# Spreading output chunks, the last group's sum and its last projection units over steps 25 to 29 of a cross-attention block

**Profile.** How to read it: one execution, slowest core, us unless ns; L and a number is a source line. 1 busy time by engine, 2 the same in 40 slices (tenths; PEclk the granted TensorE clock), 3 DMA queues, 4 the chain that set the end, 5 groups by cost and what they waited for, 6 DMA issues and landing times.

```text
span 188.5 us, 6822 instructions; the slowest of 8 cores (186.9 to 188.5 us)
## 1 busy us (share of the span) xinstructions
PE 177.7 (94%) x2884; PEld 149.2 (79%) x2884; DVE 137.3 (73%) x283; ACT 127.0 (67%) x239; POOL 67.1 (36%) x115
## 2 busy tenths in 40 slices
PE   6589999899999999999999999999998899999995
PEld 6478787777777877878878778788876888799994
DVE  1349888777467779877777798777759989764761
ACT  3388887888566667976666679766654966856350
POOL 1210697655423309264430092540007350054100
PEclk9999999999999999999999999999999999999999
DMA  4993170400000000000000000000000000000101
GB/s 95 280 286 100 78 240 31 118 0 3 2 3 3 0 3 3 0 3 0 5 3 0 5 3 0 3 3 0 3 3 0 5 3 3 0 3 0 43 17 56
DMA packets 4254, 6.67 MB, mean 35 GB/s; under 512 B 992, under 2 KB 2656, under 8 KB 4224
## 3 DMA queue, kind: packets, MB, share of 16 engines
q1 hardware_dynamic: 3792, 6.10, 11.0%
q10 hardware_dynamic: 432, 0.13, 0.3%
HBM read 5.71 MB, written 0.52 MB: 33 GB/s over the span
## 4 chain that ended last, share of the span: by engine, by line
PE 63%; DVE 12%; POOL 9%; issue 9%; DMA 3%; ACT 2%; ACTq 0%; POOLq 0%
PE proj_ps L668 12%; PE proj_ps L669 9%; PE proj_ps L670 9%; PE scores_ps L739 7%; PE turn_ps L753 4%; PE heads_ps L766 4%; PE heads_ps L823 4%; PE sum_ps L668 4%; PE sum_ps L670 3%; PE sum_ps L669 3%; POOL z L322 3%; DMA be_col<-in_ln_b 3%; POOL h_lo L329 3%; DVE row_max L566 3%; DVE probs L569 2%
## 5 line engine op out<-in xcount | busy, mean ns | idle before, releaser
L450 ACT ACTIVATE heads_hi<-heads_ps 128x512 fp32r<-128x512 f32 x32 | 19.1, 598 | 25.1 <-PE heads_ps L766 25.0
L566 DVE TENSOR_REDUCE row_max<-scores_ps 128x8 f32<-128x512 f32 x32 | 22.0, 687 | 17.1 <-PE scores_ps L739 17.1
L575 DVE TENSOR_REDUCE row_sum<-probs 128x8 f32<-128x512 f32 x32 | 21.9, 683 | 11.8 <-ACT probs L444 11.1
L739 PEld LDWEIGHTS scores_ps<-keys,queries 64*64 64x64 f32 x1024 | 18.0, 134 | 12.2 <-issue 6.8
L579 DVE TENSOR_TENSOR probs<-probs,row_inv 128x512 f32<-128x512 f32 x32 | 23.3, 727 | 1.1
L739 PE MATMUL scores_ps<-keys,queries 64*64 64x64 f32 x1024 | 22.5, 224 | 1.1 <-ACT queries L434 0.6
L586 DVE TENSOR_TENSOR heads_lo<-heads_ps,heads_hi 128x512 fp32r<-128x512 f32 x32 | 21.8, 681 | 2.3 <-ACT heads_hi L450 2.3
L444 ACT ACTIVATE probs<-probs 128x512 f32<-128x512 f32 x32 | 20.0, 625 | 5.0 <-DVE probs L569 5.0
L569 DVE TENSOR_TENSOR probs<-scores_ps,row_max 128x512 f32<-128x512 f32 x32 | 22.1, 692 | 1.1
L311 POOL TENSOR_TENSOR var_eps<-mean_var,eps_sb 128x2 f32<-128x2 f32 (+1 forms) x8 | 1.7, 209 | 59.5 <-DVE mean_var L544 59.5
L766 PE MATMUL heads_ps<-probsT,vals 64*64 64x64 f32 x1024 | 21.0, 219 | 1.6 <-ACT probsT L439 1.6
(11 more groups left out here) (118 smaller groups left out, 412.4 us busy)
## 6 DMA issues: line engine op xcount, KB each, us to landing
wo_raw<-in_wo SPq DMA_DIRECT2D x2, 512.0 KB, 6.7
wq_raw<-in_wq SPq DMA_DIRECT2D x2, 256.0 KB, 6.3
wv_raw<-in_wv SPq DMA_DIRECT2D x1, 512.0 KB, 7.6
wq_raw<-in_wq SPq DMA_DIRECT2D x1, 512.0 KB, 3.5
wp_raw<-in_wp SPq DMA_DIRECT2D x1, 512.0 KB, 7.9
out_y<-xs SPq DMA_DIRECT2D x8, 64.0 KB, 1.6
c_raw<-in_ctxT SPq DMA_DIRECT2D x1, 384.0 KB, 8.7
wk_raw<-in_wk SPq DMA_DIRECT2D x1, 384.0 KB, 4.6
```

What stands on the lines that cost most here:

```text
L566: dve.tensor_reduce(top, sc, AX_X, ALU.max).then_inc(max_done, 1)
L575: dve.tensor_reduce(row_sum[:, s % 2, :], e, AX_X, ALU.add).then_inc(norm_sum_done, 1)
L739: mm = pe.matmul(scores_ps[c * SEQ:(c + 1) * SEQ, r, (2 * j + b) * SEQ:(2 * j + b + 1) * SEQ], queries[rows, chunk, cols], keys[rows, chun ...
```

**Old kernel.**

| what | value |
|---|---|
| time, median of 3 runs | 191.36 us (190.09 to 191.85) |
| time of the profiled execution | 190.3 us |
| its span, slowest core (2) | 188.5 us (all cores: 186.9 to 188.5) |
| busy PE / DVE / ACT / POOL | 94% / 73% / 67% / 36% |
| granted TensorE clock | 1.0 on all cores |
| first scores matmul of steps 25 to 31, PE timeline | 131.14, 137.78, 141.31, 145.22, 151.27, 154.65, 158.57 us |
| matmul x2 that turns the first part of the last sum, behind step 31 | 163.00 us |

**Task.**

```python
h = _ln(x, g1, be1)
x = _attn(h, h, Wq1, Wk1, Wv1, Wo1, bo1) + x
h = _ln(x, g2, be2)
x = _attn(h, context, Wq2, Wk2, Wv2, Wo2, bo2) + x
h = _ln(x, g3, be3)
y = h @ Wp + bp
a, gate = (y[..., :FF_HID], y[..., FF_HID:])
x = a * jax.nn.gelu(gate, approximate=False) @ W2 + b2 + x
```

**Modification.** Of the four output chunks of half 5 (the second half of group 2), which step 25 computed, two move to step 26. The sum, its turn, the residual and the statistics of group 2 come one step later (27 for 26), the turn of its normalised tokens too (29 for 28), and with it the first output chunks of the last group (half 6, first two pairs: 29 for 28). The last four projection units, one each in steps 26 to 29, come two by two: both key units in step 27, both query units in step 28.

```diff
     if s in (LAST_STEP, LAST_STEP + 1):
         return duo_units("kq"[s - LAST_STEP], LAST, 1, 0)
-    if s < LAST_STEP + 6:
-        n = s - LAST_STEP - 2
-        return [("kq"[n // 2], LAST, HCH + 2 * (n % 2), 1)]
+    if s in (LAST_STEP + 3, LAST_STEP + 4):
+        return duo_units("kq"[s - LAST_STEP - 3], LAST, 1, 1)
     return []
...
-        _step = 2 + _c // 2 if _h == 0 else _c if _h % 2 == 0 else _c // 2 if _h < HALVES - 3 else 0
+        _step = 2 + _c // 2 if _h == 0 else _c if _h % 2 == 0 else _c // 2
         OUT_AT.setdefault(4 * _h + 5 + _step, []).append((_h, _c, None))
-for _s, _h, _d in ((LAST_STEP + 4, HALVES - 2, 0), (LAST_STEP + 6, HALVES - 1, 0), (LAST_STEP + 7, HALVES - 2, 1),
+for _s, _h, _d in ((LAST_STEP + 5, HALVES - 2, 0), (LAST_STEP + 6, HALVES - 1, 0), (LAST_STEP + 7, HALVES - 2, 1),
...
-SUM_TURN_AT = {11: 0, 19: 1, 26: 2}
-LN_TURN_AT = {4: 2, 13: 3, 21: 4, 28: 5}
+SUM_TURN_AT = {11: 0, 19: 1, 27: 2}
+LN_TURN_AT = {4: 2, 13: 3, 21: 4, 29: 5}
```

**Effect.** Faster: a run takes 1.3% less time than it did.

The kernel after takes 188.15 us (median of 6 runs, 187.55 to 189.10). The kernel before, run beside it, takes 191.82 us (6 runs, 190.09 to 193.05). The ratio is 0.9869 with a 95% interval of 0.9827 to 0.9911, so the change wins 0.9% to 1.7%. The ratios in this document count only the runs in the faster of the two states that this program shows on its eight cores, while the medians take all runs, and a ratio is not the quotient of the medians beside it (here 0.981).

The account below looks back on a forecast made before the run. The limit was taken to alternate: TensorE in long steps 25 and 28, VectorE between them. The terms 1.40 + 1.02 - 0.4, about 2.0 us won, led to 189.4 us, range 188.4 to 191.2 us.

Parts of the forecast that it names:

- Step 25, 1.40 us: Step 25 loses two output chunks of 0.70 us on TensorE, so step 26 begins 1.40 us earlier, at 136.4 us.
- Step 27, hidden under VectorE: Step 27 takes the sum turn and two units, about 4.3 us on TensorE, under VectorE's 5.13 us.
- Step 28, 1.02 us: Step 28 drops the turn and 1.45 us of chunks; VectorE no longer waits, 3.67 instead of 4.69 us.
- What is given back: Step 29, taking the turn and chunks, gives back about 0.3 us, step 30 0.1 us; 0.4 us in the sum.
- Behind step 31 it passes on whole: Behind step 31 TensorE is busy almost without a gap, so the gain of about 2.0 us reaches the end whole.
- The way to the other side: Step 29's turn waits for POOL, chunks for its copy; a chain ending 2.5 us later loses all, 191.9 us.
- the forecast's chances: Whole kernel: faster by over 1% has 0.49, within 1% 0.48, slower by over 1% 0.03.

**Why the prediction was right, and where its sum was off.**

**The outcome and its cause.** The kernel went from 191.82 to 188.15 us, a ratio of 0.9869 (0.9827 to 0.9911); 189.4 us with a range of 188.4 to 191.2 had been forecast from a median of 191.36 us. The measured median lies 0.25 us under that range; the kernel before took 191.82 us beside it, and the measured change (2.5 us by the ratio, 1.7 to 3.3) agrees with the forecast 2.0 us. The main cause is the balance between TensorE and VectorE in steps 25 to 29: TensorE's work left steps 25 and 28, where VectorE stood waiting for it, for steps 26, 27 and 29, in which TensorE had time left or had run ahead of VectorE (in step 29 by 1.48 us: scores at 147.81, their row maximum at 149.29 us). The part from step 25's scores to the turn of the last sum, called the stretch here, took 31.85 us before and 30.02 us after, mean of eight cores, 1.83 us less. The two halves of the change only work together. With two output chunks moved from step 25 to 26 and the sum delayed, but the last four projection units left one by one in steps 26 to 29, the stretch took 31.43 us (0.42 won). With these units paired in steps 27 and 28 and nothing else changed it took 32.55 us (0.70 lost). Alone, the two would add to a loss of 0.28 us; together they win 1.83. The same pairing costs 0.70 us where TensorE limits step 28, which still holds the turn and the first chunks of the last group, and saves 1.41 us where VectorE limits steps 27 and 28 and TensorE limits 26 and 29.

**Step 25, 1.40 us: right.** The prediction said that two chunks of 0.70 us less let step 26 begin 1.40 us sooner. Step 25 went from 6.64 to 5.25 us. With these chunks alone put back, it took 6.64 us again and 1.31 us of the gain was gone.

**Step 27, hidden under VectorE: right.** Two units and the sum's turn were to fit under VectorE's 5.13 us. TensorE took 4.23 us there, and VectorE 5.12 us from row maximum to row maximum, without a gap; TensorE began the next step's scores at 143.97 us, 1.65 us before VectorE took them up.

**Step 28, 1.02 us: right.** Without the turn and the first chunks of the last group, VectorE's step of 4.69 us was to shrink to 3.67 us, and it did.

**What is given back: mis-sized.** The prediction put it at 0.4 us: 0.3 in step 29, 0.1 in step 30, nothing in step 26, "about 3.7 us on either engine". From row maximum to row maximum, step 29 went from 3.69 to 4.03 us (0.34 given back) and step 30 from 3.68 to 3.81 us (0.13). Steps 26 and 27 together went from 8.80 to 8.89 us (0.09): TensorE needs 3.77 us for step 26 with the two chunks, so it sets the pace by a narrow margin where VectorE needed 3.68 us with the chunks put back in step 25. That is 0.56 us in all. With 1.39 us won in step 25 and 1.02 us in step 28, 1.39 + 1.02 - 0.56 = 1.85 us is what core 2 won, not 2.0. The row maxima of steps 30 and 31 before, for step 30's 3.68 us:

```profile
155.72 0.68 DVE L566 TENSOR_REDUCE row_max<-scores_ps 128x8 f32<-128x512 f32 x1
...
159.40 0.68 DVE L566 TENSOR_REDUCE row_max<-scores_ps 128x8 f32<-128x512 f32 x1
```

**Behind step 31 it passes on whole: right.** From the first turn of the last sum to the end the program takes 25.49 us before and 25.50 us after, mean of eight cores.

**The way to the other side did not open.** The change could have lost what it won if the turn of the normalised tokens in step 29 had waited for GpSimd (POOL), and the output chunks behind it for ScalarE's copy. On POOL the tokens were ready at 145.66 + 3.13 = 148.79 us, and TensorE came to the turn at 149.34 us, held up by 0.22 us of waiting for the transposed probabilities. The PE timeline of core 2 after, step 29, and POOL's last normalisation ahead of it:

```profile
147.81 0.69 PE L738 MATMUL scores_ps<-keys,queries 64*64 64x64 f32 x32
148.72 0.69 PE L765 MATMUL heads_ps<-probsT,vals 64*64 64x64 f32 x32 [0.22 <-ACT probsT L438]
149.34 0.66 PE L683 MATMUL sum_ps<-ident,z 128*128 128x128 f32 x4
```

```profile
145.66 3.13 POOL L321 TENSOR_SCALAR z<-xs,mean_var,rstd 128x128 f32<-128x128 f32 x4
```

The margin is 0.55 us; POOL's chain was not the one that ended last. The first output chunk of the step began at 150.97 us without a wait.

**What stays open.** The ratio's centre, 2.5 us, is more than the 1.83 us of the stretch. Repeating the change gave 0.9875 (0.9796 to 0.9954); 1.83 us of 191.8 would be 0.990, inside both intervals. The mean span of the eight cores, where the metric takes the slowest core, points to the smaller figure. Over the runs that the ratios count and that have a record of their cores, it is 187.19 us before (18 runs) and 185.39 us after (10 runs), or 1.8 us less. It also follows the stretch in the three other kernels: 0.45 us less than before with the units one by one (the stretch: 0.42 less), 0.79 us more with the units paired alone (0.70 more), 0.58 us less with the chunks put back (0.53 less). So the rest of the 2.5 us is not a gain of all cores. The start of step 25 scatters from 129.06 to 132.75 us over the cores of one execution, and the rest is read as this scatter in the slowest core; that last step is argued, not shown. The ratio came out 1.3% down, but whether the gain is above 1%, on which the forecast's chances were split almost evenly, is not settled: 1.83 us is 0.95%. Nor is it known how the 0.42 us divide between the two moved chunks and the later sum.

**What to carry to other kernels.**

In a pipeline of steps, write down for each step what each engine needs, and move work only from a step that the engine limits into one that another engine limits; a projection unit, which takes TensorE 0.75 us (two run from 141.24 to 142.74 us in step 27 after), cost 0.64 to 0.77 us in the first kind of step and nothing in the second. Judge the parts of such a change together, since a part may lose alone and win with the other. The Trainium skill, page "Perfetto Trace Analysis", section "Optimization Strategy", says that where the most-contended engine changes over time, interleaving the regimes may help; this case's trace agrees, with 1.83 us from moving work between steps alone. Where the effect is smaller than the scatter of the start-up, compare a fixed stretch of the trace on all cores: here it repeated to within 0.03 us over two executions of the kernel after, while that kernel's run times lay between 187.39 and 190.08 us.

**What the runs showed of the hardware that was not expected.**

VectorE's normalising multiply, both inputs in SBUF, takes 0.69 us, but 0.89 us when POOL's low-part subtract runs beside it. The DVE timeline of core 2 after, the multiplies of steps 28 and 29, and POOL's work beside the second:

```profile
148.69 0.69 DVE L578 TENSOR_TENSOR probs<-probs,row_inv 128x512 f32<-128x512 f32 x1
...
152.36 0.89 DVE L578 TENSOR_TENSOR probs<-probs,row_inv 128x512 f32<-128x512 f32 x1
```

```profile
151.97 1.87 POOL L328 TENSOR_TENSOR h_lo<-h_raw,h_hi 128x256 fp32r<-128x256 f32 x2 [3.18 <-ACT h_hi L418]
```

In all four places of this trace where the multiply overlaps this subtract it took 0.89 or 0.90 us. Before, the multiply that overlaps this subtract in step 28 took 0.90 us. The Trainium skill, page "SBUF — State Buffer", section "Who interferes with whom", says that a VectorE instruction with two SBUF inputs contends with a GpSimd instruction that reads SBUF. The trace agrees by 0.20 us here, and only in part: the multiply of step 27 ran from 145.01 us beside POOL's power for the normalisation (144.53 to 145.56 us), which reads SBUF too, and still took 0.69 us. GpSimd loses time as well: of the two subtracts shown as one row (x2), the first took 0.74 us and the second, which began 0.30 us after the multiply, 1.18 us. No run here tells the reason apart. It decided little: step 30's row maximum came 0.76 us behind the start of its scores (152.56 to 153.32), as in step 26 (135.97 to 136.73), so it followed TensorE and not the slow multiply.
